# Tokens scattered into expert regions instead of gathered by slot, with unrolled expert slots

### Which function is being tuned?

```python
def reference(x, ctx, Wq, Wk, Wv, Wo, bo, centroids, gamma, beta, W1, b1, W2, b2):
    # x [2, 512, 128], ctx [2, 32, 128]; 16 heads of 8; E = 8 experts, F = 512
    h = layernorm(x)
    q, k, v = split_heads(h @ Wq.T), split_heads(ctx @ Wk.T), split_heads(ctx @ Wv.T)
    x = x + merge_heads(softmax(causal(q @ k.T / sqrt(8))) @ v) @ Wo.T + bo
    f = layernorm(x)                                   # 1024 tokens
    s = f @ centroids.T
    expert = argmax(s, axis=1)
    alpha = sigmoid(s of the own expert)
    z = (f - mean(f)) * rsqrt(var(f) + 1e-5) * gamma[expert] + beta[expert]
    y = f + relu(z @ W1[expert].T + b1[expert]) @ W2[expert].T + b2[expert]
    return x + alpha * y + (1 - alpha) * f
```

### What does the change do?

Each expert gets a region of 1024 rows in the DRAM buffer, and a ninth region stays blank. Nine stores clear all of it early (zeros, and the row number 4096 as "nobody"). The position of a token is its expert's region plus its rank, so no inverse list is made: GpSimd scatters each of the eight tiles with one indirect DMA. Rows carry the token's number. Routing goes in groups of 3, 2 and 3 tiles, the first two within attention. A slot is then 128 rows in a line, and SyncE reads it by a plain DMA at an address from a register; it also reads each slot's W1, b1, gamma and beta from DRAM into one of fifteen buffers. The output is still sent by indirect DMA, with the number in the row as index. The slots are unrolled. Bias and relu are one pass per chunk, two chunks on ScalarE and two on VectorE; alpha times b2 is made on ScalarE and added on GpSimd. The last group's roots come from ScalarE's square root instead of GpSimd's power. Some attention steps are reordered.

```diff
-ROW = D + 3
-PARTS = ((0, 6), (6, 8))
-ROOTS = ((0, 3), (3, 6), (6, 8))
+ROW = D + 7
+REGION = B * T
+GROUPS = ((0, 3), (3, 5), (5, 8))
...
-    rows = nc.dram_tensor("token_rows", [B * T, ROW], F32, kind="Internal").ap()
+    rows = nc.dram_tensor("token_rows", [(E + 1) * REGION, ROW], F32, kind="Internal").ap()
...
-            sp.dma_start(w1s[:, :, :], w1).then_inc(s_w1, 16)
+            sp.wait_ge(s_blank, 2)
+            sp.wait_ge(s_xt[1], 16)
+            for e in range(E + 1):
+                sp.dma_start(rows[e * REGION:(e + 1) * REGION, :].rearrange("(p k) d -> p k d", p=P), blank[:, :, :]
+                             ).then_inc(s_cleared, 16)
...
-            for k, (first, end) in enumerate(PARTS):
-                sp.wait_ge(s_paya, k + 1)
-                sp.wait_ge(s_za, k + 1)
-                sp.dma_start(row_tiles[:, first:end, :], pay[:, first:end, :]).then_inc(s_written, 16)
+            sp.wait_ge(s_tab, 1)
...
+            def weights(n):
+                sp.dma_start(wl[:, n, :], wx[bass.ds(ee[n], 1), :, :].rearrange("a p n -> p (a n)")
+                             ).then_inc(s_wl[n], 16)
+
+            def slot(n):
+                sp.dma_start(zl[:, n, :], rows[bass.ds(oo[n], P), :]).then_inc(s_zl[n], 16)
+
+            for n in range(4):
+                weights(n)
+            sp.wait_ge(s_scat, 16 * NT)
+            for n in range(3):
+                slot(n)
+            for n in range(4, NS):
+                weights(n)
+                slot(n - 1)
+            slot(NS - 1)
...
+            def scatter(n):
+
+                g = [first <= n < end for first, end in GROUPS].index(True)
+                pool.wait_ge(s_pos, g + 1)
+                pool.wait_ge(s_z, n + 1)
+                if g == 2:
+                    pool.wait_ge(s_ratio, 1)
+                nc.gpsimd.indirect_dma_start(
+                    out=rows, out_offset=bass.IndirectOffsetOnAxis(ap=pos[:, n:n + 1], axis=0),
+                    in_=pay[:, n, :], in_offset=None,
+                    bounds_check=(E + 1) * REGION - 1, oob_is_err=False).then_inc(s_scat, 16)
...
             roots(0)
+            ratios(0)
+            pool.wait_ge(s_id, 1)
+            pool.wait_ge(s_cleared, 16 * (E + 1))
+            scatter(0)
             roots(1)
...
+            scatter(1)
+            ratios(1)
+            for n in range(2, NT):
+                scatter(n)
...
+            def with_bias(n):
+
+                pool.wait_ge(s_t2, n + 1)
+                nc.gpsimd.tensor_tensor(t3[:, n, :], ab2[:, n, :], t2[:, n, :], ALU.add).then_inc(s_t3, 1)
+
+            def send(n):
+
+                pool.wait_ge(s_fin, n + 1)
+                pool.wait_ge(s_zl[n], 16)
                 nc.gpsimd.indirect_dma_start(
-                    out=zl[:, n % LANES, :], out_offset=None,
...
...
-                nc.scalar.copy(w1c[:, par, :], w1s[:, bass.ds(e, 1), :].rearrange("p a n -> p (a n)")
-                               ).then_inc(s_w1c, 1)
...
+            nc.scalar.activation(tiny[:, 1:2], tiny[:, 0:1], ACT.Sqrt)
+            act.wait_ge(s_u2, 3)
+            late = slice(*GROUPS[2])
+            nc.scalar.activation(sd2[:, :, late], u2[:, :, late], ACT.Sqrt).then_inc(s_sd2, 1)
+            for n in range(5, NT):
+                make_z(n)
...
+            def relu(n):
+                act.wait_ge(s_wl[n], 16)
+                act.wait_ge(s_h, 2 * n + 1)
...
+                for c in (0, 1):
+                    last = nc.scalar.activation(hts[:, n % 2, c * P:(c + 1) * P], h_of(n, c), ACT.Relu,
+                                                bias=wl[:, n, WL["b1"] + c:WL["b1"] + c + 1])
+                last.then_inc(s_ra, 1)
...
+            link_all(*[moments(n) for n in range(3)], top_score(0))
+            variances2(0)
+            shift(6)
+            apply(4)
+            stats2(3)
+            link(is_top(0))
+            link(top_code(0))
+            link(first_top(0))
+            onehot(0)
             shift(7)
+            stats2(4)
+            link(own_rank(0))
+            apply(5)
             copy_pt(6)
...
+            link_all(whole_rank(0), moments(3), moments(4), top_score(1))
+            place(0)
+            variances2(1)
+            link(is_top(1))
+            link(top_code(1))
+            link(first_top(1))
+            onehot(1)
...
+                nc.vector.scalar_tensor_tensor(pos[:, t], mx2[:, t], float(REGION), rank[:, t], ALU.mult,
+                                               ALU.add).then_inc(s_pos, 1)
...
+            keep_clock_up(0, 5)
+            rank_tiles(2)
+            keep_clock_up(0, 26)
...
+            turn_z(0)
+            turn_z(1)
+            first(0)
+            for n in range(NS):
+                if n + 2 < NS:
+                    turn_z(n + 2)
+                if n + 1 < NS:
+                    first(n + 1)
+                second(n)
```

More of the change, by code:

```diff
@@ L27 @@
 NS = NT + E - 1
-ROW = D + 3
-LANES = 6
-LOOPS = (NS - 3) // LANES
-TAIL = LOOPS * LANES
+ROW = D + 7
+REGION = B * T
+RATIO, MEAN, VAR, TOP, R0, R1, ID = range(D, D + 7)
 YW = D + E
@@ L39 @@
 PA_W = 328
[L40 to L43, removed]
+PB = dict(wo=0, wot=128, cen=256, bo=264, vmask=265, heads=269)
+PB_W = 301
+CF = dict(ident=0, gap=128, desc=136, slot=144, off=160, id=176)
+CF_W = 184
+WL = dict(w1=0, b1=512, gam=516, bet=517)
+WL_W = 518
 CM = dict(ident=0, causal=128)
 CM_W = 256
-CB = dict(before=0, ones=128, lane=256)
-CB_W = 384
-PARTS = ((0, 6), (6, 8))
-ROOTS = ((0, 3), (3, 6), (6, 8))
+CB = dict(before=0, ones=128)
+CB_W = 256
+GROUPS = ((0, 3), (3, 5), (5, 8))
 HH = H // 2
@@ L192, in mixed, with ranks, h_of @@
             return ps[:, bank, 0:P], ps[:, bank, P:2 * P]
[L194 to L202, removed]
+        def ranks(g):
+            first = 0 if g == 2 else 2 * P
+            width = GROUPS[g][1] - GROUPS[g][0] + (g == 2)
+            return ps[:, (4, 4, 7)[g], first:first + width * E].rearrange("p (t e) -> p t e", e=E)
+        def h_of(n, c):
+            return ps[:, n % 2 * 2 + c // 2, c % 2 * P:(c % 2 + 1) * P]
         block = ctx.enter_context(nc.Block())
@@ L256, in add_bo, with roots @@
                                         pbs[:, PB["bo"]:PB["bo"] + 1].to_broadcast([P, T]), ALU.add).then_inc(s_xb, 1)
[L258 to L274, removed]
+            def roots(g):
+                t = slice(*GROUPS[g])
+                pool.wait_ge(s_u2, g + 1)
+                nc.gpsimd.tensor_scalar(less[:, t], pay[:, t, MEAN], -1.0, None, ALU.mult)
+                link(to_minus_half(pay[:, t, R0:R1 + 1].rearrange("p t k -> p k t"), u2[:, :, t]))
+                nc.gpsimd.tensor_tensor(nmr[:, t], less[:, t], pay[:, t, R1], ALU.mult).then_inc(s_nmr, 1)
@@ L348, in copy_pt @@
                     act.wait_ge(s_o, n - 1)
-                nc.scalar.copy(pt[:, n % 2, cols], turned(n, cols)).then_inc(s_pt, 1)
+                nc.scalar.copy(pt[:, n % 2, :], ps[:, TURNED, :]).then_inc(s_pt, 1)
             def log_sums(n):
@@ L363, in _ @@
             weigh(0)
+            act.wait_ge(s_cent, 1)
+            nc.scalar.copy(cfs[:, CF["gap"]:CF["gap"] + E], ps[:, 5, D:YW]).then_inc(s_cents, 1)
             copy_pt(0)
             weigh(1)
+            act.wait_ge(s_woc, 1)
+            nc.scalar.copy(pbs[:, PB["cen"]:PB["cen"] + E], ps[:, 5, YW:YW + E]).then_inc(s_wocs, 1)
             act.wait_ge(s_q, 3)
@@ L369, in _, with make_z @@
             invert(0)
+            def make_z(n):
+                g = [first <= n < end for first, end in GROUPS].index(True)
+                act.wait_ge(s_oh, min(g, 1) + 1)
+                act.wait_ge(s_nmr, g + 1)
+                nc.scalar.activation(pay[:, n, 0:D], y_of(n)[:, 0:D], ACT.Identity,
+                                     scale=pay[:, n, R1:R1 + 1], bias=nmr[:, n:n + 1]).then_inc(s_z, 1)
             for n in range(1, 6):
@@ L412, in relu @@
-            def relu(n, par):
-                act.wait_ge(s_hs, n + 1 + CREDIT)
-                act.wait_ge(s_f, n + 1)
-                nc.scalar.activation(hts[:, par, :], hs[:, par, :], ACT.Relu).then_inc(s_hts, 1)
-            regs = [act.alloc_register(name=f"act_end{k}") for k in range(3)]
-            act.load(regs[0:2], etab[0:1, 0:2])
-            act.load(regs[2:3], etab[0:1, NS - 1:NS])
-            e_end = [act.snap(r, min_val=0, max_val=E - 1) for r in regs]
-            for n in range(2):
-                stage(n, n, n, 0, e_end[n], later=False)
@@ L424, in _ @@
-            regs = [act.alloc_register(name=f"act_expert{k}") for k in range(LANES)]
-            with act.Fori(0, LOOPS) as i:
-                act.load(regs, etab[0:1, bass.ds(i * LANES + 2, LANES)])
-                ee = [act.snap(r, min_val=0, max_val=E - 1) for r in regs]
-                for j in range(LANES):
-                    stage(i * LANES + 2 + j, j % 2, (2 + j) % LANES, i + (2 + j) // LANES, ee[j])
-                    relu(i * LANES + j, j % 2)
-            stage(NS - 1, 0, (NS - 1) % LANES, (NS - 1) // LANES, e_end[2])
@@ L432, in _ @@
```

(196 more changed lines are left out.)

426 lines of the change are left out of this document (152 added, 274 removed).

### Where does the old version spend its time?

How to read it: one execution, slowest core, us unless ns; L and a number is a source line. 1 busy time by engine, 2 the same in 40 slices (tenths; PEclk the granted TensorE clock), 3 DMA queues, 4 the chain that set the end, 5 groups by cost and what they waited for, 6 DMA issues and landing times.

```text
span 85.0 us, 1986 instructions
## 1 busy us (share of the span) xinstructions
PE 67.1 (79%) x570; PEld 50.8 (60%) x571; DVE 52.7 (62%) x177; ACT 45.5 (54%) x109; POOL 43.4 (51%) x63
## 2 busy tenths in 40 slices
PE   3999989999996969729319999999886899995000
PEld 1383566755653744305009989999785899994000
DVE  0036991998788579998211578778716888876000
ACT  0613049578776366291252899886944988440000
POOL 7002910040000189950787786877878778765800
PEclk9999999999999999999995699999999999999985
DMA  1999999960000000232012121101100001100000
GB/s 20 297 288 400 449 447 416 447 293 8 0 0 0 15 0 0 71 118 63 0 38 58 28 57 37 53 15 29 30 26 28 31 0 40 35 21 0 1 0 0
DMA packets 4664, 8.21 MB, mean 97 GB/s; under 512 B 906, under 2 KB 3732, under 8 KB 4400
## 3 DMA queue, kind: packets, MB, share of 16 engines
q1 hardware_dynamic: 3120, 6.53, 20.2%
q0 software_dynamic: 960, 1.07, 5.0%
q10 hardware_dynamic: 576, 0.50, 2.0%
HBM read 7.51 MB, written 1.52 MB: 106 GB/s over the span
## 4 chain that ended last, share of the span: by engine, by line
PE 49%; DVE 11%; POOL 10%; issue 10%; ACT 6%; DMA 5%; DVEq 3%; ACTq 2%; POOLq 0%
PE ps L931 10%; PE ps L939 9%; PE ps L799 4%; PE ps L751 4%; PE ps L775 4%; DVE hs L704 3%; PE ps L813 3%; DMA zl<-token_rows,idx 3%; POOL r L245 3%; DMA token_rows<-pay 3%; PE ps L833 3%; PE ps L825 2%; POOL out L305 2%; PE ps L816 2%; DVE fb L711 2%
## 5 line engine op out<-in xcount | busy, mean ns | idle before, releaser
L297 POOL DMA_INDIRECT zl<-token_rows,idx x15 | 15.4, 1029 | 7.5 <-DMA token_rows<-pay 3.2
L931 PE MATMUL ps<-zts,w1c 128*128 128x128 f32 x120 | 17.3, 292 | 1.0 <-DVE zts L696 1.0
L305 POOL DMA_INDIRECT out<-fin,idx x15 | 15.1, 1008 | 5.5 <-issue 4.9
L931 PEld LDWEIGHTS ps<-zts,w1c 128*128 128x128 f32 x120 | 16.1, 209 | 1.3 <-DVE zts L696 1.3
L939 PE MATMUL ps<-w2s,hts 128*128 x120 | 16.0, 277 | 0.8 <-ACT hts L415 0.6
L939 PEld LDWEIGHTS ps<-w2s,hts 128*128 128x128 f32 x120 | 14.5, 192 | 1.3 <-issue 1.3
L704 DVE TENSOR_TENSOR hs<-ps,pbs 128x512 f32<-128x512 f32 x15 | 10.3, 684 | 5.0 <-PE ps L931 4.2
L402 ACT COPY w1c<-w1s 128x512 f32 x15 | 9.2, 614 | 5.7 <-PE ps L931 3.7
L415 ACT ACTIVATE hts<-hs 128x512 f32<-128x512 f32 x15 | 9.3, 620 | 4.8 <-PE ps L939 3.6
L751 PE MATMUL ps<-filler 128*128 128x512 bf16 x34 | 9.9, 438 | 1.8 <-POOL filler L225 1.3
L696 DVE TENSOR_SCALAR zts<-ps,gsel,bsel 128x128 f32<-128x128 f32 x15 | 6.1, 404 | 4.3 <-PE ps L924 4.0
(11 more groups left out here) (122 smaller groups left out, 97.8 us busy)
## 6 DMA issues: line engine op xcount, KB each, us to landing
w1s<-in_w SPq DMA_DIRECT2D x1, 2048.0 KB, 10.5
w2s<-in_w SPq DMA_DIRECT2D x1, 2048.0 KB, 16.6
xts<-in_xt SPq DMA_DIRECT2D x2, 256.0 KB, 4.6
xs<-in_x SPq DMA_DIRECT2D x2, 256.0 KB, 4.9
b2b<-in_b SPq DMA_DIRECT2D x1, 512.0 KB, 6.2
token_rows<-pay SPq DMA_DIRECT2D x1, 393.0 KB, 3.8
zl<-token_rows,idx POOLq DMA_INDIRECT x15, 2.5
out<-fin,idx POOLq DMA_INDIRECT x15
```

Of the source, the lines that this page charges most:

```text
L297: nc.gpsimd.indirect_dma_start(out=zl[:, n % LANES, :], out_offset=None, in_=rows, in_offset=bass.IndirectOffsetOnAxis(ap=idx[:, n:n + 1], ...
L305: nc.gpsimd.indirect_dma_start(out=out_rows, out_offset=bass.IndirectOffsetOnAxis(ap=idx[:, n:n + 1], axis=0), in_=fin[:, n, :], in_offset ...
L931: last = mm(ps[:, par, c * P:(c + 1) * P], w1c[:, par, c * P:(c + 1) * P], zts[:, par, :], start=True, stop=True)
```

### What were the times without the change?

| what | value |
|---|---|
| time, median of 3 (lowest to highest) | 86.2 us (86.18 to 86.66) |
| the profiled execution | 86.8 us, span 85.0 us |
| granted TensorE clock, mean | 0.964 |
| busy TensorE / VectorE / ScalarE / GpSimd | 67.1 / 52.7 / 45.5 / 43.4 us |
| DMA | 8.21 MB |

### Faster or slower?

Slower: a run takes 3.3% more time than it did.

The kernel takes 89.43 us (89.11 to 89.83) against 86.43 us for the kernel before in the same comparison, a ratio of 1.033 with the 95% interval 1.024 to 1.042: 3% slower. The profiled execution took 89.19 us with a span of 87.4 us, 2.4 us above the 85.0 us before.

What follows compares the result with a forecast made beforehand. A relay from the last projection to the first expert slot, then fifteen slots, was taken to bound the kernel; start +3.5, slots -2.3, tail -1.4 sum to -0.2 us, leaned to about 1 us saved: 85.2 us, range 82.8 to 88.0.

Steps and rivals of the forecast that it cites:

- the start of the slots: Relay up to the first expert slot: first turn at about 47 us, 3.5 us later than before.
- eight scatters on GpSimd before any slot can be read, done near 43: GpSimd, ahead of the slots: scatters start near 30, eight at 1.3 us plus 2.7 for roots, end near 43.
- The sum: Whole kernel: 3.5 - 2.3 - 1.4 = -0.2 us, leaned down to about 1 us saved, as scatters may overlap attention more.
- write landing 2 us, load 2 us: Between last scatter and first turn: landing takes 2 us, the plain load 2 us, first turn about 47.
- attention stretched by 1.5 us: Attention's VectorE steps: routing of the first two groups among them pushes the last projection 1.5 us back, to 33.
- slots 2.3 us shorter: First turn to TensorE's end: 34.2 us before, 31.9 unrolled (28.4 plus about 3.5), so 2.3 us less.
- The 3.5 us put down for filling the slots and for a lower clock after the idle gap: Within the slots: about 3.5 us added to 15 x 1.89 = 28.4 us, for filling and a lower clock.
- tail 1.4 us shorter: TensorE's end to start of last send: 2.2 us before, about 0.8 now, so 1.4 us less.
- The strongest way to slower: Before the first slot: scatters and stretched attention together delay it by 6 us, and the time is 88.
- this side: Whole kernel: slower by over 1%, given a chance of 0.32.

### Why was the prediction wrong?

The prediction was 85.2 us, faster by 1 us, with 88.0 as the upper end of its range; measured were 89.4 us, 3.3% more than the kernel before. The step that failed is the start of the slots: the first turn was put at 47 us, 3.5 us later than before, and came at 49.71, 6.25 us later.

**The main cause.** The last write of the tokens starts 5.9 us later, because GpSimd gives out eight scatters one after another. In the kernel before, SyncE wrote all tokens in two stores, and the first gather waited for both. The chain of the kernel before has the second store (start, length, what), and the timeline of the changed kernel the third scatter:

```profile
37.41 2.23 DMA token_rows<-pay
```

```profile
36.87 1.03 POOL L291 DMA_INDIRECT token_rows<-pay,pos  x1 [0.81 <-POOL pay L282]
```

From the start of the last write to the first turn it took 6.05 us before and takes 6.39 us now, so both kernels pay a landing and a load. What grew is what stands ahead of it: when the old last store started, at 37.41, only the third of the eight scatters was on its way, and the last of the five behind it starts at 43.32. Unrolled slots and a shorter end give back 3.85 us of the 6.25 us, and the span grew by 2.4.

Three parts were measured one by one, as ratios to the kernel before: 1.033 for the changed kernel; 1.010 with 30 more clock-keeping matmuls in the idle gap, so 2.3% is the low clock; 0.995 when the first four W1 loads also went out early and at fixed addresses; 0.977 when, besides, three of eight scatters were left out (with 14 clock-keeping matmuls fewer, and from two executions). The first and the last of these steps are clear of each other's intervals, the last just so (0.990 and 0.989); the step from 1.010 to 0.995 overlaps (1.001 to 1.018 and 0.990 to 1.000), but there the profile shows 2.0 us less from the last scatter to the slot's data.

**Step: eight scatters on GpSimd before any slot can be read, done near 43.** The mechanism was right and the strongest term; its size was 1.3 us short, half of what the first turn was late. GpSimd started them at 30.77 instead of 30, its roots and ratios between them took 3.1 us instead of 2.7 (13.53 us from the first start to the last end, less eight times 1.3), and the last one ended at 44.30 us. The sum was then lowered by another 0.8 us, since the scatters might overlap attention more; they did not.

**Step: write landing 2 us, load 2 us.** This term was mis-sized by 1.4 us, the other half: from the end of the last scatter to the first turn it took 5.41 us, not 4. The scatter had landed 3.59 us after its start and the slot load took 2.60 us. With W1 loads 0 to 3 out of the way the same two took 2.3 and 1.8 us, and the slot's data was there 3.34 us after the end of the scatter, so the estimate of 4 would have been ample. SyncE's W1 loads, given out from 43.51 us, just when the last scatter began, cost 2 us there. That they could not go out earlier is due to SyncE: the expert table was written at 39.4 us, and reading 30 registers and giving out the first load took until 43.5 (the reads alone 1.70 and 1.51 us in the run where they were on the chain). I had counted neither. The Trainium skill, on the page "DMA: Bandwidth & Descriptors", section "Anatomy of one DMA — SWDGE (gpsimd) path", gives about 2.0 us as the fixed part of such a DMA, most of it the wait for the write to be confirmed. The 2.3 us of the scatter with no loads beside it come near that, the 3.59 us beside four loads do not.

**Step: attention stretched by 1.5 us.** About right in size (the last projection came 1.95 us later), wrong as a cost: with the second group's routing moved behind attention the projection came 0.76 us earlier, the last scatter at 43.24 against 43.32, and the ratio was 1.032 against 1.033. GpSimd's queue runs from 30.8 to 44.3 us whatever attention's end does. It starts 1.1 us after the first group's positions (made at 29.66, within attention); no run moved those.

**Step: slots 2.3 us shorter.** Right: it came out at 2.58 us, from 34.24 to 31.66. The loop turn is gone, where TensorE lost 1.66 us of 60 to 70 us. The 3.5 us put down for filling the slots and for a lower clock after the idle gap were 3.3 us. What they hid is how much of them was the clock, and that only the changed kernel pays for it. Its gap is 8.03 us long, and its first passes took 2.08, 1.71 and 1.25 us instead of 0.89; with 30 more clock-keeping matmuls it took 2.35 us less from the first turn to the last send. The kernel before had 2.25 us of gap and passes of 1.71 and 1.45 us, and keeping its clock up changed nothing (0.997, interval 0.992 to 1.002), since its first slots waited for gathers given out every 1.30 us. As a term of its own, worth 2.3 us, it would have named its remedy.

**Step: tail 1.4 us shorter.** Half of it: from TensorE's end to the last send 1.57 instead of 2.24 us. The last two results come 0.90 us apart (80.51 and 81.41), but the send before the last starts only 0.79 us after its result, and two sends are 1.28 us apart. Another 0.6 us was saved behind the last send, which no run explains.

**Range and other side.** The strongest way to slower was named, scatters and stretched attention delaying the first slot by 6 us, for 88 us. The delay was 6.25 us, and attention's end had no part in it; with the forecast's own 2.3 and 1.4 us taken off, 6 us would have given 88.5, above its range. At 0.32 this side was held too unlikely.

Not settled: how much of the start the nine early stores of blanks cost, 4.98 MB in all (540 KB each). They were given out from 8.8 to 18.1 us and landed in at most 7.3 us, so the first scatter did not wait for them, but they may slow attention. They were not left out in any run, since the rows that nobody fills are read from them.

### What carries over to other kernels?

When one or two stores become a scatter per tile, count the scatters that are still to be given out when the last tile is ready: here five, 1.28 us each on one engine, all ahead of the first reader. The landing and the load behind them were paid before as well. Before changing what fills a gap, ask what the gap does to TensorE's clock and who waits behind it: at the low clock the first passes took 2.4 us longer in the changed kernel, where matmuls set the pace, and this cost 2.3 us; in the kernel before they took 1.4 us longer and it cost nothing measurable, as a gather set the pace. A load whose address comes from a register can go out only after the register is read; see that it does not then go out beside the transfer on the critical path.

### What did the runs show of the hardware?

- The landing of the last GpSimd scatter of 128 rows, from its start: 2.3 us with no other loads given out beside it (three runs), 3.33 us with one W1 load of 259 KB, 3.50 to 3.61 us with four (three runs). In the two runs with 56 clock-keeping matmuls two scatters in mid-queue took 2.9 to 3.4 us with no load of SyncE beside them; why stays open. A 67.5 KB load behind them took 1.8 us with no W1 load near it, 1.9 us behind one given out 3.3 us before it, 2.5 to 2.9 us behind four given out 3.6 us before it, and 3.96 us behind one given out 0.5 us before it (one profile).
- SyncE read 15 registers in 1.70 and another 15 in 1.51 us; with what surrounds them 4.1 us passed from the table to the first load that uses them.
- TensorE's clock was still granted whole from 40 to 45 us, with the last matmul at 41.7, and was at 0.51 from 45 to 50 and at 0.50 from 50 to 55 us, though slots ran from 49.71 on.
